# Gate logits turned to token order by transposes, with their two halves added on VectorE, in a decoder layer

## What was changed

The gate's 16 rows (8 of the high parts' product, 8 of the low parts') were brought to token order by a product with a 16x8 matrix that also adds row n and row n + 8. Now the matrix is a 16x16 identity, TensorE transposes the 16 rows to 16 columns a token block, and VectorE adds columns 0 to 7, the bias, and then columns 8 to 15, with a wait between its two additions. The second addition releases the bank.

```diff
--- before.py
+++ after.py
@@ -1079,7 +1079,7 @@
         row_space = sb("row_space", [64, S])
         gate_t = row_space[0:16, :]
         w_rows = row_space[32:64, :]
-        fold = sb("fold", [16, 8])
+        fold = sb("fold", [16, 16])
         b_up = sb("b_up", [P, UNITS, ET])
         b_sw = sb("b_sw", [P, 1 + N, ET])
         b_gate = sb("b_gate", [P, C, NE])
@@ -1300,8 +1300,7 @@
 
             mark(scratch, ALU.not_equal, 0, [[-1, P]], 1)
             pool.memset(half[:], -0.5).then_inc(s_prep, 1)
-            mark(fold[:], ALU.not_equal, 0, [[-1, NE]], 1)
-            mark(fold[:], ALU.not_equal, -NE, [[-1, NE]], 1)
+            mark(fold[:], ALU.not_equal, 0, [[-1, 2 * NE]], 1)
             step(pool.affine_select(out=least[:], in_=least[:], compare_op=ALU.is_ge, fill=0.0, base=0,
                                     pattern=[[-1, NE], [1, NE]], channel_multiplier=0))
             step(pool.memset(pick[0:16, 0:1], 1.0))
@@ -1429,8 +1428,8 @@
                 pe.wait_ge(s_small, 3)
                 pe.wait_ge(s_gatecopy, c + 1)
                 for t in range(TT):
-                    mm = pe.matmul(bank(c, ("gate", 0))[:, t * NE:(t + 1) * NE], gate_t[:, t * P:(t + 1) * P],
-                                   fold[:], start=True, stop=True)
+                    mm = pe.transpose(bank(c, ("gate", 0))[:, t * 2 * NE:(t + 1) * 2 * NE],
+                                      gate_t[:, t * P:(t + 1) * P], fold[:])
                 mm.then_inc(s_tok, 1)
 
             def sw(c, u):
@@ -1618,9 +1617,10 @@
 
             def logits(c):
                 dve.wait_ge(s_tok, c + 1)
-                dve.tensor_tensor(lg[:], bank(c, ("gate", 0))[:, 0:TT * NE].rearrange("p (t n) -> p t n", t=TT),
-                                  b_gate[:, c % C, :].unsqueeze(1).to_broadcast([P, TT, NE]),
-                                  ALU.add).then_inc(s_lg, 1)
+                parts = bank(c, ("gate", 0))[:, 0:TT * 2 * NE].rearrange("p (t n) -> p t n", t=TT)
+                link(dve.tensor_tensor(lg[:], parts[:, :, 0:NE], b_gate[:, c % C, :].unsqueeze(1).to_broadcast([P, TT, NE]),
+                                       ALU.add))
+                dve.tensor_tensor(lg[:], lg[:], parts[:, :, NE:2 * NE], ALU.add).then_inc(s_lg, 1)
                 dve.wait_ge(s_lg, c + 1)
 
             def ranks(c):
```

## The computation

```python
for j in range(C):                                   # C = 2
    gate = xt @ Wg[j] + bg[j]                        # 512 -> NE = 8 logits a token
    _, ids = jax.lax.top_k(gate, K)                  # K = 6 of 8
    in_top = jax.nn.one_hot(ids, NE, dtype=gate.dtype).sum(-2) > 0
    w = jax.nn.softmax(jnp.where(in_top, gate, -jnp.inf), axis=-1)
    h = jnp.einsum('th,nhe->nte', xt, Wup) + bup[:, None, :]      # N = 6 experts, E = 256
    h = jax.nn.silu(jnp.einsum('nte,nef->ntf', h, Wsw) + bsw[:, None, :]) * h
    eo = jnp.einsum('nte,neh->nth', h, Wdn) + bdn[:, None, :]
    out = jnp.einsum('nth,tn->th', eo, w[:, :N])
    sh = (xt @ Wsu + bsu).reshape(-1, S, E)          # S = 2 shared units
    sh = _swiglu(sh, Wsa, bsa)
    out = out + sh.reshape(-1, S * E) @ Wsd + bsd
    xt = res + out
```

## Baseline

| | |
|---|---|
| median of 3 runs | 1415.83 us (1414.96 to 1417.72) |
| profiled execution | 1414.84 us, span 1413.1 us |
| mean granted TensorE clock | 0.991 |
| PE busy | 1357.1 us (96%), 6792 instructions |
| PE weight loads busy | 1111.8 us (79%) |
| VectorE busy | 841.4 us (60%), 1878 instructions |
| ScalarE busy | 532.2 us (38%) |
| chain that ended last | PE 64%, DVE 1%; by line L1385 25%, L1456 24%, L1445 12% |

### Profiler output for the unedited kernel

How to read it: one execution, slowest core, us unless ns; L and a number is a source line. 1 busy time by engine, 2 the same in 40 slices (tenths; PEclk the granted TensorE clock), 3 DMA queues, 4 the chain that set the end, 5 groups by cost and what they waited for, 6 DMA issues and landing times.

```text
span 1413.1 us, 18601 instructions
## 1 busy us (share of the span) xinstructions
PE 1357.1 (96%) x6792; PEld 1111.8 (79%) x6792; DVE 841.4 (60%) x1878; ACT 532.2 (38%) x1181; POOL 204.8 (14%) x220
## 2 busy tenths in 40 slices
PE   8989989999988699999999999999999999999997
PEld 5868877877866488888888888888888888888885
DVE  4866676676576578654565446547455556544555
ACT  3881882693594254231222123213123112212321
POOL 2451251142131155200000000000000000000000
PEclk9999999999999799999999999999999999999999
DMA  8832831842730344101102101011100110210100
GB/s 268 237 107 62 290 100 43 270 118 75 227 103 0 99 134 120 53 1 45 39 22 68 38 1 35 11 60 61 45 1 11 35 59 2 68 38 1 38 8 30
DMA packets 54299, 106.75 MB, mean 76 GB/s; under 512 B 6160, under 2 KB 15120, under 8 KB 52928
## 3 DMA queue, kind: packets, MB, share of 16 engines
q1 hardware_dynamic: 54208, 105.56, 24.3%
HBM read 73.99 MB, written 31.56 MB: 75 GB/s over the span
## 4 chain that ended last, share of the span: by engine, by line
PE 64%; DVE 1%; ACT 0%; DMA 0%; issue 0%; SPq 0%; POOLq 0%; POOL 0%; DVEq 0%
PE ring L1385 25%; PE acc L1456 24%; PE ring L1445 12%; PE ring L1409 1%; PE ring L1432 1%; PE acc L1502 1%; PE acc L1475 0%; DMA stage<-in_Wsu 0%; PE ring L1527 0%; DVE stats L1656 0%; DVE stage L1652 0%; DVE h_lo L1597 0%; DVE g_lo L1616 0%; DVE h L1610 0%; SPq L1241 0%
## 5 line engine op out<-in xcount | busy, mean ns | idle before, releaser
L1358 ACT ACTIVATE ring<-ring,b_sw 128x512 f32<-128x512 f32 x128 | 84.6, 662 | 375.7 <-PE ring L1445 375.7
L1610 DVE TENSOR_TENSOR h<-h,ring 128x512 f32<-128x512 f32 x128 | 87.5, 684 | 208.5 <-ACT ring L1358 208.4
L1385 PE MATMUL ring<-x_parts_hi,w_up_hi 128*128 128x512 f32 x512 | 201.7, 394 | 1.5 <-DVE w_up_lo L1568 0.9
L1385 PE MATMUL ring<-x_parts_hi,w_up_lo 128*128 128x512 f32 x512 | 200.0, 391 | 0.0
L1385 PE MATMUL ring<-x_parts_lo,w_up_hi 128*128 128x512 f32 x512 | 200.0, 391 | 0.0
L1344 ACT ACTIVATE h<-ring,b_up 128x512 f32<-128x512 f32 x128 | 88.2, 689 | 216.2 <-PE ring L1385 198.8
L905 DVE CUSTOM_DVE_ANT_0 a_probs<-a_s,a_dist 128x512 f32<-128x512 f32 (+3 forms) x256 | 110.2, 486 | 59.4 <-PE a_s L745 53.3
L547 ACT ACTIVATE a_probs<-a_probs,a_ntop 128x512 f32<-128x512 f32 (+3 forms) x256 | 140.2, 557 | 3.5 <-DVE a_ntop L905 3.5
L1596 DVE CAST h_hi<-h 128x512 fp32r<-128x512 f32 x128 | 54.5, 425 | 125.5 <-ACT h L1344 125.5
L1318 POOL TENSOR_SCALAR rstd<-mv 128x1 f32<-128x1 f32 x16 | 3.9, 245 | 815.2 <-DVE mv L1658 814.9
L1385 PEld LDWEIGHTS ring<-x_parts_hi,w_up_hi 128*128 128x128 f32 x512 | 96.5, 189 | 22.2 <-DVE w_up_lo L1568 1.7
(11 more groups left out here) (215 smaller groups left out, 2672.4 us busy)
## 6 DMA issues: line engine op xcount, KB each, us to landing
qk_parts<-a_nat SPq DMA_DIRECT2D x32, 512.0 KB, 4.3
a_stack_q<-qk_parts SPq DMA_DIRECT2D x48, 256.0 KB, 5.0
a_stack_k<-qk_parts SPq DMA_DIRECT2D x48, 256.0 KB, 7.0
wb<-expert_weights SPq DMA_DIRECT2D x48, 256.0 KB, 3.5
a_x<-in_x SPq DMA_DIRECT2D x4, 1024.0 KB, 9.2
x_rows<-a_x SPq DMA_DIRECT2D x16, 256.0 KB, 6.4
stage<-x_rows SPq DMA_DIRECT2D x16, 256.0 KB, 5.0
out_rows<-stage SPq DMA_DIRECT2D x16, 256.0 KB, 4.7
```

The lines of the kernel that those rows point to most:

```text
L1358: act.activation(z[:], z[:], ACT.Silu, bias=b_sw[:, sw_of(u), m:m + 1]).then_inc(s_silu, 1)
L1385: mm = pe.matmul(bank(c, (f"h{m}", u))[:], w_up[a][:, u, k, m * P:(m + 1) * P], xt[b][:, k, :], start=(k == 0 and n == 0), stop=(k == KT - ...
L1610: dve.tensor_tensor(h[:, m, :], h[:, m, :], bank(c, (f"z{m}", u))[:], ALU.mult).then_inc(s_zread, 1)
```

## Expected

TensorE's stream was taken to bound the feed-forward part. A gain of 0.44 us a round with the gap kept, or 0.74 without, times eight gave 3.5 to 5.9 us; forecast 1411.8 us, range 1409.6 to 1414.2.

## Timing with the edit

New time over old: 0.9973, so close to no change.

The changed kernel takes 1411.87 us (median of 12 runs, 1409.86 to 1413.81) against 1415.55 for the kernel before on the same chips. The ratio is 0.9973, 95% interval 0.9965 to 0.998, so 2.8 to 5.0 us faster. The profiled execution has a span of 1410.4 us.

The account below looks back on a forecast made before the run.

Parts of the forecast that it names:

- TensorE's stream decides: Feed-forward part: TensorE sets the end, waiting once for 0.5 us from 490 us on; shortening its stream shortens the kernel.
- Each pass priced at 0.11 us: Fold in each round: eight passes at about 0.11 us make 0.88; four transposes at 0.11 each make 0.45.
- the likeliest case: Fold in each of eight rounds, gap kept: from 1.19 us to about 0.75, a gain of 0.44 a round.
- The gap of 0.31 us: Ahead of the fold's first load: 0.31 us of its 1.19, not hidden under the product before; likelier kept, with 16 rows.
- upper case: Fold in each round, gap gone too: from 1.19 us to 0.45, a gain of 0.74 a round.
- VectorE's addition is off the path: Gate in each round: one more 128x32 addition, about 0.2 us with its link, delays the bank's release without delaying TensorE.
- some 2 us: Gate's bank in each round: TensorE needs it again only some 2 us after the logits are read.

## Looking back

### Why the prediction was right, and what it mis-sized

The prediction was 1411.8 us, range 1409.6 to 1414.2, with 0.68 on faster by over 0.2%. Measured were 1411.87 us and a ratio of 0.9973. The forecast gain was 4.0 us and the measured one 3.7. The mechanism held; the price of a transpose and the reading of the gap did not.

**Main cause.** TensorE sets the end in the feed-forward part, and the fp32 product that folded and turned the gate's rows stood in its stream in each of eight rounds with eight passes of 0.98 us together. The transposes need four, 0.35 us together. From the last product ahead to the second behind it is 1.64 us before and 1.00 after. With the transposes alone turned back into a product, and the added VectorE work kept, it was 1.64 again and the time was that of before (1416.67 against 1416.11 us, ratio 1.0, interval 0.999 to 1.0009).

**TensorE's stream decides.** The prediction held that whatever shortens TensorE's own stream in the feed-forward part shortens the kernel. Right. Once the first round's weights were there, it waited once in both kernels, for 0.5 us. Making each round's set of four transposes five times cost 7.2 to 7.7 us, of 7.9 that its pace in the trace gives, so what is put into this stream comes out at the end.

**Each pass priced at 0.11 us.** Right for the product, wrong for the transposes. With each round's set made five times, a pass of the folding product follows the one before after 0.112 us and a 16-column transpose after 0.062. The prediction had taken 0.11 from the kernel's transposes of 128 rows and 128 columns, and it does hold for those: with the gate's rows carried as 128, its four transposes are 0.11 apart. Four times 0.05 is 0.2 us a round: the prediction forecast a gain of 0.44 us a round as the likeliest, and the trace shows 0.64 there and 0.62 as the mean of seven periods. Eight times 0.112 less four times 0.062 is 0.65. This is the term that was mis-sized.

**The gap of 0.31 us.** The prediction called 0.31 us of the fold's cost the gap ahead of its first load, and held that it would stay. It stayed, but it was mis-read, as a sum of three. The step from the last product to the first pass is 0.32 us where 0.23 is normal, so the gap itself costs 0.09. Another 0.11 lies behind the passes (0.34 against 0.23), and the passes have 0.98 and not eight times 0.11, 0.88. The prediction's upper case was a gain of 0.74 us a round, with the gap gone. The changed kernel keeps its gap, so that isn't its case. When the gate's product had all its 128 rows copied and transposed, with a 128x128 identity, the gap did go and the stretch was 0.90 us, 0.74 less than before and 0.10 less than in the changed kernel (0.09 by the periods). It is the 0.45 us for four transposes, beside two products at 0.23, that the prediction had read from the weights' transposes.

**VectorE's addition is off the path.** Right. With its first addition made four times the kernel took 1410.73 us, no more than the changed one. The bank came free 0.22 us before TensorE wanted it, so the slack holds for about three more additions and ends there. The prediction's "some 2 us" of slack was 1.76 in a round of before; after the change it was 0.91 us (616.34 to 617.25). The prediction counted the later release, and not that TensorE, with its shorter stream, comes to the bank 0.62 us sooner.

**Why the sum still met the time.** Part of this is luck, as two things offset each other. The trace gives 5.0 us for eight rounds, over the 3.5 that the likeliest case rested on; the medians differ by 3.7, with 2.8 to 5.0 inside the interval. In the profiled execution the feed-forward part began 1.3 us later than before and the first round's fold another 0.6, which hid 1.9 us, and 0.3 more went behind TensorE's last product. Of the 1.3 us, 1.1 were there at the 41st product, 19 us into the program, long before the changed instructions; the 0.6 is what a granted clock of 0.66 in place of 0.70 costs over those 12 us. The part started at 485.29 and 485.36 us in the two traces with the old set-up of the folding matrix, and between 485.78 and 486.68 in the five with the new one. Whether that is chance, or something that the programs differ in systematically, was not settled. Of the unprofiled executions there is no trace, so how much of the step from 5.0 to 3.7 us arises in this way isn't shown. So the predicted figure is closer to the measured one than its terms deserve.

The Trainium skill, Perfetto Trace Analysis, under Transposes, says to do logical transposes in transpose mode and not as a standard matmul. The trace agrees here: with the same operands 0.35 us against 0.99. The Trainium skill, TensorEngine Tiling (Array Packing), under Key Properties, says that a change of the tiling mode drains TensorE. The gap of 0.09 us that the 16-row operand shows, and that the 128-row operand doesn't, would fit that. No run here shows it: neither a drain nor a tiling mode is in the trace, and the experiment changed the rows and the columns together.

### What to carry to other kernels

A small fp32 product that mostly moves data showed as two passes here, on a saturated TensorE; where a transpose does the moving and a VectorE with time to spare the adding, the passes halve, and with 16 rows and 16 columns each got cheaper too. Price a pass from one of the same mode and shape, and read a stretch by the distance of starts from the last instruction ahead to the second behind, since gaps and tails lie at both ends. An operand with few rows can cost more at its edges than a padded one: here 16 rows and columns took 0.09 us a round more than 128. Where a profile's span moves by less than the rounds in it do, compare the start of the first round.

### What the runs showed of the hardware

In the kernel whose folding product was made five times a round, forty small fp32 passes stand in a row (16 rows, 8 columns each, 4.6 us at full pace). The granted clock fell from 1.00 to 0.50 (1.2 GHz) at each of the eight, in three rounds during the passes and in five just behind them, though the profile's windows show TensorE busy throughout. It stayed there for 41 us in all, and the profiled execution was 48 us longer, where the passes themselves account for 29. With twenty 16-column transposes in a row (1.34 us) the granted clock stayed 1.00, and from the second product behind them on the pace was 0.23 to 0.24 us.

A 16-column fp32 transpose, with its weight load of 128 columns, follows the one before after 0.062 us, a pass of the fp32 product with the same operand rows after 0.112, although the records give 208 and 252 ns as their durations. The pass of the product takes 0.112 with 8 columns and with 16, and a transpose of 128 rows and 128 columns 0.11.
